# Three of seven block products in one PSUM bank each, sums shared out anew, and a shorter preparation, in a residual linear layer with LoRA

## The chip, the cores and the metric

The kernel runs on one core of a Trainium2 chip. The core has five engines with an instruction queue each: TensorE (matmuls, into PSUM only), VectorE, ScalarE, GpSimd and SyncE; SyncE and GpSimd start most DMAs. They wait for each other by semaphores alone. PSUM has 8 banks of 512 fp32 columns on 128 partitions. The metric is the device time of a whole execution in microseconds, the median of several runs: 734.03 us for the kernel before (three runs, 733.66 to 734.5).

## The reference

```python
# x: (128, 64, 1024) fp32; W: (1024, 1024); b: (1024,); itok: (128,) of 0..23
base_out = einsum('bti,oi->bto', x, W) + b
A = lora_As[itok]                       # (128, 1024, 16)
Bm = lora_Bs[itok]                      # (128, 16, 1024)
lora_h = einsum('bti,bir->btr', x, A)
lora_out = einsum('btr,bro->bto', lora_h, Bm)
out = x + base_out + lora_out * 2.0
```

So 8192 rows of 1024 pass through a dense 1024 x 1024 matrix, each batch of 64 rows gets a low-rank term of its own, and bias and x are added.

## The kernel before

The rows are cut into 64 tiles of 128 (two batches each), and two tiles form a *pair*; the kernel works through 32 pairs, one *window* each. The first two and the last two windows are written out, the others are a loop with two windows in its body.

**Seven products.** A pair of tiles is a 2 x 2 block matrix A (row tile by half of the 1024 inputs), W transposed is a 2 x 2 block matrix B. Instead of eight block products the kernel makes seven from sums of blocks: A11_B11, S1_T1, A12_B21, A22_T4 (the four *with LoRA's columns*: behind the 512 output columns of the right operand, TA_hi, stand 64 columns of LoRA's A), and S2_T2, S4_B22, S3_T3 (right operand TB_hi, no such columns). S1 to S4 are sums of blocks of x (`sum_x`), T1 to T4 sums of blocks of W, made once in the preparation. The outputs are C11 = A11_B11 + A12_B21, C12 = A11_B11 + S2_T2 + S1_T1 + S4_B22, C21 = A11_B11 + S2_T2 + S3_T3 + A22_T4, C22 = A11_B11 + S2_T2 + S3_T3 + S1_T1.

**Three matmuls for one.** Each operand is split into a rounded part (fp32r) and the rest, *hi* and *lo*; a product is x_hi by W_hi, x_hi by W_lo and x_lo by W_hi. A product has four steps (`step`, 128 of its 512 inputs each), and a step has these three, each in two halves of 256 output columns that go to two banks: six matmuls (L677, L681, L684). With LoRA's columns the second half is 320 or 288 wide.

**LoRA.** The extra columns give h, spread over the four products; ScalarE copies them out (`copy_h`, L403), VectorE adds, turns and splits them into hT (`h_split`, L515 to 534). In the middle of S4_B22, TensorE multiplies hT with B_split for three of the four outputs (`lora_rest`, L713); the fourth follows in the next window behind A11_B11 (`lora_22`). B_split also holds the bias.

**Order.** All queues are written out by hand in `window`. TensorE: A11_B11, fourth LoRA term of the pair before, S1_T1, A12_B21, A22_T4, S2_T2, S4_B22 with three LoRA terms in its middle, S3_T3. PSUM has four slots of two banks; A11_B11, S2_T2 and S3_T3 add up in one slot and are copied out in between (P1, U2, U3), S1_T1 and S4_B22 in another. ScalarE copies out and rounds x, A and B (`x_high`, `A_high`, `B_high`); VectorE turns x (`turn_x`), makes the sums, the lo parts (`x_low`, `A_low`, `B_low`), and four additions of an accumulator and a held copy (`sum_out`, L541). GpSimd adds x to a finished tile by an accumulating DMA and stores it; SyncE loads x, A and B a window or two ahead. In the last window x is loaded and added on VectorE.

**Preparation.** TensorE multiplies the identity with itself (`WARM_UP` times, L794) until W's first quarter is there, turns W block by block (`turn_W`, L773, two records for each fp32 matmul), and takes blocks off (`take_off`, L783, matmuls of 512 columns). ScalarE rounds each piece (`W_high`, L435), VectorE makes the rest (`W_low`, L630), and TensorE waits for both before it reuses a bank. Two operations on VectorE split the bias (L640, L643). GpSimd makes the sums and lo parts of the first x.

## Time and profile before

| | |
|---|---|
| median of three runs | 734.03 us (733.66 to 734.5) |
| profiled execution | 733.03 us, span 731.2 us |
| TensorE matmul busy | 722.1 us, 99%, 5828 records |
| VectorE busy | 584.1 us, 80% |
| ScalarE busy | 373.0 us, 51% |
| GpSimd busy | 107.6 us, 15% |
| DMA | 121.92 MB, 167 GB/s mean |

The span is what the trace covers; the execution's own time has 1.8 us around it. Busy time of matmuls overlaps, as each record is longer than the distance to the next, so the distance between starts tells what a matmul costs. In the time lines a row is: start, duration, engine, source line, operation, output<-inputs, shape, how many were merged, and in brackets how long the engine stood idle before it and who released it. On VectorE and ScalarE, too, the next instruction may start a little before the last has ended.

### The profile page before, as it was taken

The page shows a single profiled execution, that of the slowest core. Times are in us where ns is not written, and L with a number is a line of the kernel's source. Part 1 is how long each engine was busy: PE and PEld are TensorE (multiplying, and loading weights), DVE is VectorE, ACT ScalarE, POOL GpSimd, SP SyncE. Part 2 cuts the span into 40 slices and gives each one's busy share as a digit, 9 for nine tenths or more (in the row PEclk, how much of TensorE's full clock was granted, in tenths as well). Part 3 has the DMA queues.
Part 4 walks back from the last instruction along what each step waited for, and adds up shares of the span by engine and source line. Part 5 has one row for each costly group of instructions (what it writes and reads, how often), then busy time and mean ns, then how long its engine had stood idle before and what let it go on. Part 6 is the DMA issues. An engine that isn't in the chain of part 4 may idle for free.

```text
span 731.2 us, 18772 instructions
## 1 busy us (share of the span) xinstructions
PE 722.1 (99%) x5828; PEld 719.3 (98%) x5828; DVE 584.1 (80%) x971; ACT 373.0 (51%) x624; POOL 107.6 (15%) x148
## 2 busy tenths in 40 slices
PE   8899999999999999999999999999999999999997
PEld 8799999999999999999999999999999999999997
DVE  2997787788788788778778878778877878877874
ACT  4755554455555445555445555445555544555541
POOL 1701111011111011111101111101111110111110
PEclk9999999999999999999999999999999999999999
DMA  9438678789877879977778987787987787897853
GB/s 284 105 80 178 143 171 173 164 175 189 157 172 166 159 165 194 184 151 166 162 163 182 186 162 159 169 162 167 195 162 168 162 157 165 194 186 145 168 161 117
DMA packets 227817, 121.92 MB, mean 167 GB/s; under 512 B 206931, under 2 KB 207444, under 8 KB 227798
## 3 DMA queue, kind: packets, MB, share of 16 engines
q0 software_dynamic: 18000, 65.54, 39.2%
q1 hardware_dynamic: 209794, 56.13, 38.9%
q8 instruction: 10, 0.16, 0.1%
q14 instruction: 9, 0.07, 0.0%
q10 hardware_dynamic: 4, 0.01, 0.0%
HBM read 88.09 MB, written 33.55 MB: 166 GB/s over the span
## 4 chain that ended last, share of the span: by engine, by line
PE 97%; DVE 2%; ACT 0%; issue 0%; POOL 0%; POOLq 0%
PE acc L677 31%; PE acc L684 30%; PE acc L681 29%; PE acc L713 4%; PE acc L773 1%; PE acc L794 1%; DVE W_lo L630 1%; PE acc L783 0%; PE acc L764 0%; ACT TA_hi L435 0%; DVE TA_hi L504 0%; DVE B_split L643 0%; DVE B_split L640 0%; DVE x_turned L475 0%; DVE out_sb L600 0%
## 5 line engine op out<-in xcount | busy, mean ns | idle before, releaser
L681 PE MATMUL acc<-W_lo,x_hi 128*128 128x256 f32 x1784 | 357.1, 282 | 0.0
L681 PEld LDWEIGHTS acc<-W_lo,x_hi 128*128 128x128 f32 x1784 | 295.7, 196 | 0.0
L677 PE MATMUL acc<-TA_hi,x_hi 128*128 128x256 f32 (+1 forms) x1024 | 220.0, 296 | 0.9 <-DVE W_lo L630 0.9
L684 PE MATMUL acc<-TA_hi,x_lo 128*128 128x256 f32 (+1 forms) x1024 | 213.5, 289 | 0.0
L397 ACT COPY held<-acc 128x512 f32<-128x512 f32 x127 | 74.6, 587 | 203.9 <-PE acc L684 203.9
L677 PEld LDWEIGHTS acc<-TA_hi,x_hi 128*128 128x128 f32 x1024 | 167.7, 195 | 1.3 <-DVE W_lo L630 1.3
L684 PEld LDWEIGHTS acc<-TA_hi,x_lo 128*128 128x128 f32 x1024 | 161.0, 196 | 0.0
L541 DVE TENSOR_TENSOR out_sb<-acc,held 128x512 f32<-128x512 f32 x126 | 86.7, 688 | 83.9 <-PE acc L713 43.9
L684 PE MATMUL acc<-TB_hi,x_lo 128*128 128x256 f32 x760 | 153.2, 283 | 0.0
L677 PE MATMUL acc<-TB_hi,x_hi 128*128 128x256 f32 x760 | 153.0, 283 | 0.0
L390 ACT ACTIVATE B_split<-B_raw 32x2048 fp32r<-32x2048 f32 x64 | 122.6, 1916 | 0.8
L677 PEld LDWEIGHTS acc<-TB_hi,x_hi 128*128 128x128 f32 x760 | 120.3, 196 | 0.0
L684 PEld LDWEIGHTS acc<-TB_hi,x_lo 128*128 128x128 f32 x760 | 119.8, 195 | 0.0
L376 ACT ACTIVATE x_hi<-x_sum 128x512 fp32r<-128x512 f32 x96 | 60.2, 628 | 76.1 <-PE acc L684 75.9
L320 POOL DMA_DIRECT2D out_sb<-in_x x62 | 55.6, 897 | 240.9 <-DVE out_sb L541 240.0
L322 POOL DMA_DIRECT2D out<-out_sb x62 | 34.1, 549 | 350.1 <-DMA out_sb<-in_x 344.3
L490 DVE TENSOR_TENSOR x_lo<-x_turned,x_hi 128x512 fp32r<-128x512 f32 x125 | 83.2, 686 | 1.2 <-issue 0.3
L376 ACT ACTIVATE x_hi<-x_turned 128x512 fp32r<-128x512 f32 x128 | 81.2, 634 | 0.8
L475 DVE STREAM_TRANSPOSE x_turned<-x_blk 128x1024 f32<-128x1024 f32 x64 | 75.7, 1220 | 0.1
L511 DVE TENSOR_TENSOR B_split<-B_raw,B_split 32x2048 fp32r<-32x2048 f32 x32 | 73.0, 2281 | 2.6 <-ACT B_split L390 1.6
L490 DVE TENSOR_TENSOR x_lo<-x_sum,x_hi 128x512 fp32r<-128x512 f32 x93 | 63.6, 684 | 0.0
L403 ACT COPY h_parts<-acc 128x64 f32<-128x64 f32 x128 | 27.0, 211 | 51.7 <-PE acc L684 51.7
(66 smaller groups left out, 442.6 us busy)
## 6 DMA issues: line engine op xcount, KB each, us to landing
x_blk<-in_x SPq DMA_DIRECT2D x256, 128.0 KB, 5.8
out<-out_sb POOLq DMA_DIRECT2D x63, 512.0 KB, 3.7
out_sb<-in_x POOLq DMA_DIRECT2D x62, 512.0 KB, 6.2
A_raw<-in_L_cond_lora_As SPq DMA_DIRECT2D x128, 64.0 KB, 3.9
B_raw<-in_L_cond_lora_Bs SPq DMA_DIRECT2D x128, 64.0 KB, 2.1
W_lands<-in_L_cond_W SPq DMA_DIRECT2D x2, 1024.0 KB, 6.3
out_sb<-in_L_cond_W SPq DMA_DIRECT2D x1, 1024.0 KB, 6.3
held<-in_L_cond_W SPq DMA_DIRECT2D x1, 1024.0 KB, 8.7
```

Of the source, the lines that this page charges most:

```text
L320: pool.dma_start(out_sb[:, n], tile_of(x_tiles, p, n), accum_op=ALU.add).then_inc(added[n], 16)
L322: pool.dma_start(tile_of(out_tiles, p, n), out_sb[:, n]).then_inc(stored[n], 16)
L376: nc.scalar.activation(x_hi[:, i], x_source(i), ACT.Copy).then_inc(x_hi_done, 1)
L390: nc.scalar.activation(B_split[where:where + Q], B_raw[0:Q], ACT.Copy).then_inc(B_hi_done, 1)
L397: return nc.scalar.copy(held[:, HELD_OF[what]].rearrange("p (h o) -> p h o", h=2), slot(at)[:, :, 0:OQ])
L475: nc.vector.transpose(x_turned[:, n].rearrange("p u (r b) e -> p (u r) e b", r=NQ), x_blk[:, n].rearrange("p u r (a e) -> p (u r) e a", e= ...
L490: nc.vector.tensor_tensor(x_lo[:, i], x_source(i), x_hi[:, i].bitcast(F32), ALU.subtract).then_inc(x_lo_done, 1)
L511: nc.vector.tensor_tensor(B_split[Q:2 * Q], B_raw[0:Q], B_split[0:Q].bitcast(F32), ALU.subtract).then_inc(B_lo_done, 1)
L541: nc.vector.tensor_tensor(out_sb[:, n, first:first + OH].rearrange("p (h o) -> p h o", h=2), slot(at)[:, :, 0:OQ], held[:, HELD_OF[what]]. ...
L677: pe.matmul(acc[:, 2 * at + n, 0:OQ + n * h_columns], left(x_hi, i, kt), columns(i, kt, n, h_columns), start=first and kt == 0, stop=False ...
L681: pe.matmul(acc[:, 2 * at + n, 0:OQ], left(x_hi, i, kt), W_lo[:, i, kt, OQ * n:OQ * (n + 1)], start=False, stop=False, skip_group_check=no ...
L684: last = pe.matmul(acc[:, 2 * at + n, 0:OQ + n * h_columns // 2], left(x_lo, i, kt), columns(i, kt, n, h_columns // 2), start=False, stop= ...
```

## The change

The three products without LoRA's columns now write one bank each (S2_T2 and S3_T3 share bank 6, S4_B22 has bank 7) in matmuls of 512 columns; the second and fourth LoRA terms, which go to these banks, likewise. In the last window S2_T2 and S3_T3 keep halves of 256. A11_B11 and A12_B21 add up in one pair of banks, h columns included, so C11 comes from there by one copy on ScalarE, straight to the output tile, and P1 is the only other whole copy. VectorE adds P1 to S1_T1 (`sum_g`) and builds C12 and C21 in two additions each (`part_12`, `sum_12`, `part_21`, `sum_21`), C22 in one. In VectorE's window `turn_x` moves ahead of `sum_22`, and two `x_low` ahead of `h_split`. In the preparation the matmuls on the identity are 11, the bias's first operation lies behind the second W_low and its second behind the last W_low, and the first products wait for other pieces of W.

```diff
@@ -27,11 +27,14 @@
 
 S1, S3, S2, S4 = range(4)
 
-P1_OUT, P5_OUT, Y_H_OUT, V_H_OUT, U2_OUT, U3_OUT = range(6)
-COPIES = 6
+P1_OUT, P5_H_OUT, Y_H_OUT, V_H_OUT = range(4)
+COPIES = 4
+
+
+G_SUM, C12_PART, C12_SUM, C21_PART, C21_SUM, C22_SUM = range(6)
+SUMS = 6
 
 L11, L12, L21, L22 = range(4)
...
-    WARM_UP = 18
+    WARM_UP = 11
...
+        A_BANK, Z_BANK, V_BANK, X_BANK, S_BANK = 0, 2, 4, 6, 7
+
+        def two_banks(at):
+            return acc[:, at:at + 2, 0:OQ]
...
+        BANK_OF = {A11_B11: A_BANK, A12_B21: A_BANK, S1_T1: Z_BANK, A22_T4: V_BANK,
+                   S2_T2: X_BANK, S3_T3: X_BANK, S4_B22: S_BANK}
...
+            def copy_p1(p):
+                act.wait_ge(product_done, p * PRODUCTS + A11_B11 + 1)
+                if reused(p):
+                    act.wait_ge(sum_done, (p - 1) * SUMS + C21_PART + 1)
+                else:
+
+                    act.wait_ge(W_set, AT[A22_T4, 1] + 1)
+                nc.scalar.copy(halves(held[:, P1_HELD]), two_banks(A_BANK)).then_inc(copied, 1)
...
+            def copy_c11(p):
+
+                act.wait_ge(lora_done, p * 4 + L11 + 1)
+                if reused(p):
+                    act.wait_ge(stored[0], p * 16)
+                else:
+                    act.wait_ge(W_set, AT[A22_T4, 1] + 1)
+                nc.scalar.copy(halves(out_sb[:, 0, 0:OH]), two_banks(A_BANK)).then_inc(c11_done, 1)
 
             def window(p, b):
-                if exists(p - 1):
-                    u3_out(p - 1, 1 - b)
                 x_high(S3_T3, p)
-                copy_out(p, P1_OUT, A11_B11, X_OF[b], C11)
-                copy_h(p, A11_B11, X_OF[b], 0, 0).then_inc(copied, 1)
+                copy_p1(p)
                 B_high(p, 0)
-                copy_out(p, P5_OUT, S1_T1, Z, C22)
-                copy_h(p, S1_T1, Z, 1, 0).then_inc(copied, 1)
+                copy_h(p, S1_T1, 1, 0)
+                if exists(p + 1):
+                    x_high(A11_B11, p + 1)
                 B_high(p, 2 * Q)
                 if exists(p + 1):
-                    x_high(A11_B11, p + 1)
                     x_high(S1_T1, p + 1)
-                copy_h(p, A12_B21, Y_OF[b], 0, 1).then_inc(copied, 1)
+                copy_h(p, A12_B21, 0, 0)
                 if exists(p + 1):
                     x_high(A12_B21, p + 1)
-                copy_h(p, A22_T4, V, 1, 1).then_inc(copied, 1)
+                copy_h(p, A22_T4, 1, 1)
                 if exists(p + 1):
                     x_high(A22_T4, p + 1)
                     A_high(p + 1)
-                copy_out(p, U2_OUT, S2_T2, X_OF[b], C12).then_inc(copied, 1)
+                    x_high(S2_T2, p + 1)
+                if not is_last(p):
+                    copy_c11(p)
                 if exists(p + 1):
-                    x_high(S2_T2, p + 1)
                     x_high(S4_B22, p + 1)
...
+            def sum_g(p):
+
+                dve.wait_ge(copied, p * COPIES + P5_H_OUT + 1)
+                dve.wait_ge(product_done, p * PRODUCTS + S1_T1 + 1)
+                if reused(p):
+                    dve.wait_ge(sum_done, p * SUMS)
+                nc.vector.tensor_tensor(halves(held[:, G_HELD]), two_banks(Z_BANK), halves(held[:, P1_HELD]),
+                                        ALU.add).then_inc(sum_done, 1)
+
...
+            def part_12(p):
+                dve.wait_ge(product_done, p * PRODUCTS + S2_T2 + 1)
+                dve.wait_ge(sum_done, p * SUMS + G_SUM + 1)
+                if reused(p):
+                    dve.wait_ge(stored[0], p * 16)
+                nc.vector.tensor_tensor(out_sb[:, 0, OH:O], acc[:, X_BANK], held[:, G_HELD], ALU.add
+                                        ).then_inc(sum_done, 1)
...
+            def sum_12(p):
+                dve.wait_ge(product_done, p * PRODUCTS + S4_B22 + 1)
+                dve.wait_ge(lora_done, p * 4 + L12 + 1)
+                dve.wait_ge(sum_done, p * SUMS + C12_PART + 1)
+                nc.vector.tensor_tensor(out_sb[:, 0, OH:O], acc[:, S_BANK], out_sb[:, 0, OH:O], ALU.add
+                                        ).then_inc(sum_done, 1)
+
+            def part_21(p):
+                dve.wait_ge(product_done, p * PRODUCTS + S3_T3 + 1)
                 dve.wait_ge(copied, p * COPIES + P1_OUT + 1)
-                sum_out(p, C11, Y_OF[b], P1_OUT)
-
-            def sum_12(p, b):
-                dve.wait_ge(lora_done, p * 4 + L12 + 1)
-                dve.wait_ge(product_done, p * PRODUCTS + S4_B22 + 1)
-                dve.wait_ge(copied, p * COPIES + U2_OUT + 1)
-                sum_out(p, C12, Z, U2_OUT)
-
-            def sum_21(p, b):
+                if reused(p):
+                    dve.wait_ge(stored[1], p * 16)
+                nc.vector.tensor_tensor(out_sb[:, 1, 0:OH], acc[:, X_BANK], held[:, P1_HELD], ALU.add
+                                        ).then_inc(sum_done, 1)
+
+            def sum_21(p):
                 dve.wait_ge(lora_done, p * 4 + L21 + 1)
-                dve.wait_ge(copied, p * COPIES + U3_OUT + 1)
-                sum_out(p, C21, V, U3_OUT)
-
-            def sum_22(p, b):
+                dve.wait_ge(sum_done, p * SUMS + C21_PART + 1)
+                where = halves(out_sb[:, 1, 0:OH])
+                nc.vector.tensor_tensor(where, two_banks(V_BANK), where, ALU.add).then_inc(sum_done, 1)
+
+            def sum_22(p):
                 dve.wait_ge(lora_done, p * 4 + L22 + 1)
-                dve.wait_ge(copied, p * COPIES + P5_OUT + 1)
-                sum_out(p, C22, X_OF[b], P5_OUT)
-
...
+                dve.wait_ge(sum_done, p * SUMS + G_SUM + 1)
+                nc.vector.tensor_tensor(out_sb[:, 1, OH:O], acc[:, X_BANK], held[:, G_HELD], ALU.add
+                                        ).then_inc(sum_done, 1)
...
             def window(p, b):
-                if isinstance(p, int) and p == LAST:
-                    return last_window(b)
+                if is_last(p):
+                    return last_window()
                 if exists(p - 1):
-                    sum_21(p - 1, 1 - b)
+                    part_21(p - 1)
+                    sum_21(p - 1)
                 x_low(S3_T3, p)
+                turn_x(p + 1)
                 if exists(p - 1):
-                    sum_22(p - 1, 1 - b)
-                if exists(p + 1):
-                    turn_x(p + 1)
+                    sum_22(p - 1)
                 B_low(p)
-                if exists(p + 1):
-                    sum_x(p + 1)
-                    A_difference(p + 1)
+                sum_g(p)
+                sum_x(p + 1)
+                A_difference(p + 1)
+                x_low(A11_B11, p + 1)
+                x_low(S1_T1, p + 1)
                 h_split(p)
-                if exists(p + 1):
-                    for i in (A11_B11, S1_T1, A12_B21, A22_T4):
-                        x_low(i, p + 1)
-                    A_low(p + 1)
-                    x_low(S2_T2, p + 1)
-                sum_11(p, b)
-                if exists(p + 1):
-                    x_low(S4_B22, p + 1)
-                sum_12(p, b)
+                part_12(p)
+                x_low(A12_B21, p + 1)
+                x_low(A22_T4, p + 1)
+                A_low(p + 1)
+                x_low(S2_T2, p + 1)
+                sum_12(p)
+                x_low(S4_B22, p + 1)
...
             W_low(A11_B11, 1)
+            dve.wait_ge(bias_done, 1)
+            nc.vector.scalar_tensor_tensor(B_split[BIAS, 1], B_split[BIAS, 0].bitcast(F32), bias_part[BIAS, 0:1],
+                                           B_raw[BIAS, 0], ALU.mult, ALU.add).then_inc(bias_done, 1)
             W_low(S1_T1, 0)
             turn_x(0, [0])
             W_low(S1_T1, 1)
             turn_x(0, [1])
-            dve.wait_ge(bias_done, 1)
-            nc.vector.scalar_tensor_tensor(B_split[BIAS, 1], B_split[BIAS, 0].bitcast(F32), bias_part[BIAS, 0:1],
-                                           B_raw[BIAS, 0], ALU.mult, ALU.add).then_inc(bias_done, 1)
-            dve.wait_ge(bias_done, 2)
-            nc.vector.tensor_scalar(B_split[BIAS, 0], B_split[BIAS, 1].bitcast(F32), 1.0, None, ALU.mult
-                                    ).then_inc(bias_done, 1)
             W_low(S4_B22, 0)
...
+            dve.wait_ge(bias_done, 2)
+            nc.vector.tensor_scalar(B_split[BIAS, 0], B_split[BIAS, 1].bitcast(F32), 1.0, None, ALU.mult
+                                    ).then_inc(bias_done, 1)
...
-            def step(i, b, kt):
-                at = slot_of(i, b)
-                first = i in (A11_B11, S1_T1, A12_B21, A22_T4)
-                h_columns = 2 * RR if first else 0
+            def step(i, p, kt):
+                at = BANK_OF[i]
+                if i in TB_OF and not (is_last(p) and at == X_BANK):
+
+                    start = kt == 0 and i != S3_T3
+                    pe.matmul(acc[:, at], left(x_hi, i, kt), TB_hi[:, TB_OF[i], kt], start=start, stop=False,
+                              skip_group_check=True)
+                    pe.matmul(acc[:, at], left(x_hi, i, kt), W_lo[:, i, kt], start=False, stop=False,
+                              skip_group_check=True)
+                    return pe.matmul(acc[:, at], left(x_lo, i, kt), TB_hi[:, TB_OF[i], kt], start=False,
+                                     stop=kt == KH - 1, skip_group_check=True)
+                if at == X_BANK:
+                    at = Z_BANK
...
-            SPLIT = {A11_B11: AT[S3_T3, 0], S1_T1: AT[A22_T4, 0], A12_B21: AT[S3_T3, 1], A22_T4: AT[A22_T4, 1]}
+            SPLIT = {A11_B11: AT[S3_T3, 0], S1_T1: AT[S3_T3, 1], A22_T4: AT[A22_T4, 1]}
...
+                if at in (X_BANK, S_BANK):
+                    last = pe.matmul(acc[:, at], hT[:, n], B_split[:, n, OH * half:OH * (half + 1)],
+                                     start=False, stop=True, skip_group_check=True)
+                else:
+                    for q in range(2):
...
             def window(p, b):
                 if reused(p):
-                    pe.wait_ge(out_done, (p - 1) * 4 + C11 + 1)
-                product(A11_B11, p, b)
-                if reused(p):
-                    lora_22(p - 1, 1 - b)
-                    pe.wait_ge(out_done, (p - 1) * 4 + C12 + 1)
-                product(S1_T1, p, b)
-                if reused(p):
-                    pe.wait_ge(out_done, (p - 1) * 4 + C22 + 1)
-                product(A12_B21, p, b)
-                product(A22_T4, p, b)
+                    pe.wait_ge(c11_done, p)
+                product(A11_B11, p)
+                if reused(p):
+                    pe.wait_ge(sum_done, (p - 1) * SUMS + C21_PART + 1)
+                    lora(p - 1, 1, 1, X_BANK)
+                product(S1_T1, p)
                 pe.wait_ge(copied, p * COPIES + P1_OUT + 1)
-                product(S2_T2, p, b)
-                pe.wait_ge(copied, p * COPIES + P5_OUT + 1)
+                product(A12_B21, p)
+                if reused(p):
+                    pe.wait_ge(sum_done, (p - 1) * SUMS + C21_SUM + 1)
+                product(A22_T4, p)
+                if reused(p):
+                    pe.wait_ge(sum_done, (p - 1) * SUMS + C22_SUM + 1)
+                if is_last(p):
+                    pe.wait_ge(sum_done, LAST * SUMS + G_SUM + 1)
+                product(S2_T2, p)
 
                 def lora_rest():
                     pe.wait_ge(hT_done, p + 1)
                     pe.wait_ge(B_hi_done, p * 2 + 2)
                     pe.wait_ge(B_lo_done, p + 1)
-                    lora(p, 0, 0, Y_OF[b])
-                    lora(p, 0, 1, Z)
-                    lora(p, 1, 0, V)
-
-                product(S4_B22, p, b, lora_rest)
-                if isinstance(p, int) and p == LAST:
-                    pe.wait_ge(out_done, LAST * 4 + C11 + 1)
-                    lora(LAST, 1, 1, Y_OF[b], start=True)
-                pe.wait_ge(copied, p * COPIES + U2_OUT + 1)
-                if isinstance(p, int) and p == LAST:
-                    last_product(b)
+                    lora(p, 0, 0, A_BANK)
+                    lora(p, 0, 1, S_BANK)
+                    lora(p, 1, 0, V_BANK)
+
+                product(S4_B22, p, lora_rest)
```

VectorE in a steady window, from `B_low` to the start of `h_split` (before, then after; h_rows is the first output of the split, held the output of `sum_g`):

```order
L511 TENSOR_TENSOR B_split<-B_raw,B_split 32x2048 [waits lora_done,B_hi_done]
L484 TENSOR_TENSOR x_sum<-x_turned 128x512 [waits x_turned_done]
L484 TENSOR_TENSOR x_turned<-x_turned 128x512
L484 TENSOR_TENSOR x_sum<-x_sum,x_turned 128x512 [waits x_sum_done]
L484 TENSOR_TENSOR x_sum<-x_turned,x_sum 128x512 [waits x_sum_done]
L496 TENSOR_TENSOR A_raw<-A_raw 128x2x64 [waits A_loaded]
L519 TENSOR_REDUCE h_rows<-h_parts 64x2x16 [waits copied]
```

```order
L529 TENSOR_TENSOR B_split<-B_raw,B_split 32x2048 [waits lora_done,B_hi_done]
L560 TENSOR_TENSOR held<-acc,held 128x512 [waits sum_done,product_done,copied]
L502 TENSOR_TENSOR x_sum<-x_turned 128x512 [waits x_turned_done]
L502 TENSOR_TENSOR x_turned<-x_turned 128x512
L502 TENSOR_TENSOR x_sum<-x_sum,x_turned 128x512 [waits x_sum_done]
L502 TENSOR_TENSOR x_sum<-x_turned,x_sum 128x512 [waits x_sum_done]
L514 TENSOR_TENSOR A_raw<-A_raw 128x2x64 [waits A_loaded]
L508 TENSOR_TENSOR x_lo<-x_turned,x_hi 128x512 [waits product_done,x_hi_done]
L508 TENSOR_TENSOR x_lo<-x_sum,x_hi 128x512 [waits product_done,x_hi_done]
L537 TENSOR_REDUCE h_rows<-h_parts 64x2x16 [waits copied]
```

Three more operations stand between `B_low` and the split: the sum with P1, and two `x_low` for the next pair, which stood behind the split before.

TensorE around the LoRA terms in the middle of S4_B22 (before, then after; hT is h, turned and split):

```order
L677 MATMUL acc<-TB_hi,x_hi 128x256 x2
L681 MATMUL acc<-W_lo,x_hi 128x256 x2
L684 MATMUL acc<-TB_hi,x_lo 128x256 x2
L713 MATMUL acc<-B_split,hT 128x256 [waits B_lo_done,B_hi_done,hT_done]
L713 MATMUL acc<-B_split,hT 128x256 x5
```

```order
L717 MATMUL acc<-TB_hi,x_hi 128x512
L719 MATMUL acc<-W_lo,x_hi 128x512
L721 MATMUL acc<-TB_hi,x_lo 128x512
L769 MATMUL acc<-B_split,hT 128x256 [waits B_lo_done,B_hi_done,hT_done]
L769 MATMUL acc<-B_split,hT 128x256
L764 MATMUL acc<-B_split,hT 128x512
L769 MATMUL acc<-B_split,hT 128x256 x2
```

Each pair of 256 is one of 512, and so is the middle LoRA term; the wait for hT stands where it stood.

## Rows read from the trace of the kernel before

**Rows 1.** The page: busy time and share by engine, granted clock, chain by engine.
```profile
PE 722.1 (99%) x5828; PEld 719.3 (98%) x5828; DVE 584.1 (80%) x971; ACT 373.0 (51%) x624; POOL 107.6 (15%) x148
...
PEclk9999999999999999999999999999999999999999
...
PE 97%; DVE 2%; ACT 0%; issue 0%; POOL 0%; POOLq 0%
```

**Rows 2.** Time line of TensorE, 300 to 322 us (start, us, engine, line, operation).
```profile
299.96 0.43 PE L677 MATMUL acc<-TA_hi,x_hi 128*128 128x256 f32 x2
...
305.99 0.40 PE L677 MATMUL acc<-TB_hi,x_hi 128*128 128x256 f32 x2
...
310.30 0.88 PE L713 MATMUL acc<-B_split,hT 128*128 128x256 f32 x6
...
315.33 0.43 PE L677 MATMUL acc<-TA_hi,x_hi 128*128 128x256 f32 x2
```

**Rows 3.** Time line, 0 to 35 us: matmuls of 512 columns.
```profile
12.96 0.39 PE L783 MATMUL acc<-W_lo,minus_ident 128*128 128x512 f32 x1
...
13.43 0.39 PE L783 MATMUL acc<-W_lo,minus_ident 128*128 128x512 f32 x1
...
28.02 0.39 PE L783 MATMUL acc<-W_lo,minus_ident 128*128 128x512 f32 x1
...
29.84 0.39 PE L783 MATMUL acc<-W_lo,minus_ident 128*128 128x512 f32 x1
```

**Rows 4.** Time line of VectorE, 296 to 320 us (one window).
```profile
300.30 2.28 DVE L511 TENSOR_TENSOR B_split<-B_raw,B_split 32x2048 fp32r<-32x2048 f32 x1
302.62 0.69 DVE L484 TENSOR_TENSOR x_sum<-x_turned 128x512 f32<-128x512 f32 x1
...
305.28 0.28 DVE L496 TENSOR_TENSOR A_raw<-A_raw 128x128 f32<-128x128 f32 x1
306.43 0.81 DVE L519 TENSOR_REDUCE h_rows<-h_parts 64x32 f32<-64x128 f32 x2 [0.87 <-ACT h_parts L403]
...
309.43 0.69 DVE L490 TENSOR_TENSOR x_lo<-x_turned,x_hi 128x512 fp32r<-128x512 f32 x1
310.03 0.69 DVE L490 TENSOR_TENSOR x_lo<-x_sum,x_hi 128x512 fp32r<-128x512 f32 x1
...
318.95 0.69 DVE L541 TENSOR_TENSOR out_sb<-acc,held 128x512 f32<-128x512 f32 x1 [1.44 <-PE acc L713]
```

**Rows 5.** Time line of ScalarE, 296 to 320 us.
```profile
297.56 1.92 ACT L390 ACTIVATE B_split<-B_raw 32x2048 fp32r<-32x2048 f32 x1
...
306.19 0.21 ACT L403 COPY h_parts<-acc 128x64 f32<-128x64 f32 x1 [1.58 <-PE acc L684]
```

**Rows 6.** Time line, 0 to 35 us, all engines: the preparation.
```profile
1.52 5.71 PE L794 MATMUL acc<-ident 128*128 128x128 f32 x36 [1.52 <-POOL ident L328]
...
17.51 3.85 PEld L773 LDWEIGHTS acc<-ident,out_sb 128*128 128x128 f32 x32 [1.32 <-DMA out_sb<-in_L_cond_W]
...
19.70 1.03 ACT L435 ACTIVATE TB_hi<-acc 128x1024 fp32r<-128x1024 f32 x1 [1.37 <-PE acc L773]
...
21.44 1.65 DVE L643 TENSOR_SCALAR B_split<-B_split 2x1024 fp32r<-2x1024 f32 x1
...
23.13 2.35 DVE L630 TENSOR_TENSOR W_lo<-acc,TB_hi 128x1024 fp32r<-128x1024 f32 x2
...
24.40 0.19 PEld L783 LDWEIGHTS acc<-TA_hi,minus_ident 128*128 128x128 f32 x1 [1.16 <-DVE W_lo L630]
...
33.98 0.54 PE L677 MATMUL acc<-TA_hi,x_hi 128*128 128x256 f32 x2 [0.88 <-DVE W_lo L630]
```

**Rows 7.** Time line of VectorE, 30 to 62 us: its first window.
```profile
37.58 0.69 DVE L490 TENSOR_TENSOR x_lo<-x_turned,x_hi 128x512 fp32r<-128x512 f32 x1 [0.27 <-issue]
...
46.59 0.81 DVE L519 TENSOR_REDUCE h_rows<-h_parts 64x32 f32<-64x128 f32 x2 [0.52 <-ACT h_parts L403]
```

**Rows 8.** Time line of TensorE, 33.5 to 60 us: the first window's LoRA terms.
```profile
50.46 0.88 PE L713 MATMUL acc<-B_split,hT 128*128 128x256 f32 x6
```

142 lines of the change are left out of this document (68 added, 74 removed).

## The prediction, made before the changed kernel ran

> **What bounds the kernel now.** I read the page's first part, then its chain of waits, then three time lines of one steady window (TensorE, VectorE, ScalarE), and at last the time line of the start. The first two say that TensorE is busy 99% of 731.2 us and that 97% of the chain lies on it, while VectorE is busy 80% and ScalarE 51% [rows 1]. So an edit that only moves work on the other engines is worth nothing until one of them comes late; what counts is how long TensorE takes for one instruction after another.
>
> A window is one pair of row tiles; there are 32. In TensorE's time line [rows 2] the last two of the four products with LoRA's columns (eight steps of six matmuls) run from 299.96 to 305.99: 0.754 us a step. The next 18 pairs of 256-column matmuls (S2_T2 and half of S4_B22) run from 305.99 to 310.30, 0.2394 us a pair. From 310.30 to 315.33 there are three LoRA terms (0.71) and 18 pairs more at 0.240. No row has a bracket with idle time: each matmul starts when the one before lets it. So two matmuls of 256 columns cost 0.240 us, each 106.7 ns of columns (256 at 2.4 GHz, the upper of the clock's two levels, which is granted throughout [rows 1]) and about 13 ns on top.
>
> **The change, part by part.** *Matmuls of 512.* The three products without LoRA's columns, and two of the four LoRA terms, now write one bank in one matmul where two halves went into two banks. Matmuls of 512 columns exist in the kernel of before: the preparation subtracts with them. From 28.02 to 29.84 eight of them follow one another, 227.5 ns each; soon after a wait, from 12.96 to 13.43, two take 235 [rows 3]. Like the 256 they show their columns (213.3 ns) and some 14 on top, so joining two removes one such addition: 240 - 227.5 = 12.5 ns a pair (5 ns by the slower rows, and nothing if the x operands made the addition grow with the columns, which no row of 512 has). I take 12.5, from the longest run in a row.
>
> Count of pairs: 31 windows have 36 each (three products, four steps, three pairs), 1116. In the last window S2_T2 and S3_T3 stay with 256, so 12 more. LoRA's second term comes 32 times, its fourth 31 times in this form. Sum 1191, of which 18 lie ahead of the LoRA terms of the first window and are lost there (below). 1173 x 12.5 ns = 14.7 us. For a steady window it is 38 x 12.5 = 0.475 us.
>
> *VectorE's two extra additions.* TensorE can profit only if nobody else becomes late. Adding up the output takes six additions a window where it took four. One costs 0.60 us from start to start (309.43 to 310.03) [rows 4]. VectorE's 584.1 us [rows 1] are 18.25 a window, and become 19.5 of some 21.2: it still fits, so the order decides. TensorE waits for VectorE where it hides least: in the middle of S4_B22 it needs hT, which VectorE makes in "h split". I lay the new window out from its first matmul at 0. The four first products and the LoRA term end at 16 x 0.754 + 0.23 = 12.29. S2_T2 takes 12 x 0.2275 = 2.73, half of S4_B22 1.37; so hT is wanted at 16.38. The h columns are ready 0.44 after A22_T4's end (305.99 in rows 2, the first reduction at 306.43 in rows 4, after ScalarE's small copy [rows 5]), so at 12.73. Now VectorE's side. B_low waits for ScalarE's first B_high, which waits for the fourth LoRA term at 3.24 and ends, with 0.3 for the signal, 0.2 behind the copy of P1 and its own 1.92 [rows 5], at about 5.7. Then follow B_low 2.32, the new sum 0.60, four sums of x 2.66, A's difference 0.28, two x_low moved ahead 1.20 [rows 4]: 12.8. The split takes 3.00 (306.43 to 309.43) and ends at 15.8. So it hides, with 0.6 us to spare; in the kernel of before it was 0.9 (309.43 against the LoRA terms at 310.30). What is behind it on VectorE (part 12 at 15.8, two x_low, A_low, x_low, the sum of C12 at about 18.9, x_low) ends near 20.1, and the next window's first sum cannot start before 21.5. The other waits of TensorE have microseconds: P1's copy ends near 3.9 and is wanted at 6.3; part 21 ends at 1.0 and is wanted at 3.0; C22's sum ends at 5.5 and is wanted at 12.3; part 12 ends at 16.4 and is wanted at 18.4.
>
> *ScalarE* goes from four whole and four small copies a window to two and three; it is half idle [rows 1]. Its copy of C11 starts at about 17 behind the first LoRA term and is wanted by the next window at 21.2. GpSimd's queue (add x, store) gets tile 0 about 1.6 us ahead of the window's end, and tile 1 some 1.3 later (C22's sum came 3.6 behind the window's first matmul, 318.95 [rows 4] after 315.33 [rows 2], and now comes at 4.9); with 15% busy [rows 1] I cost this, and SyncE's loads that follow the moved transposes, at nothing. If a store came late, a sum into that tile would wait first.
>
> *Preparation.* Eleven in place of 18 matmuls on the identity take away 14 of 36 records, which begin at 1.52. That brings the first turning of W forward by up to 1 us, but TensorE stands still until the third quarter of W lands at 17.51 [rows 6], so nothing is left of it. The bias's operations stood on VectorE ahead of the W_low at 23.13, though ScalarE had its piece ready at 20.73 (19.70 + 1.03), and TensorE waited 1.16 us for it at 24.40 [rows 6]. Now the first of them lies in an earlier gap, the second behind all W_low. So that wait goes, and the following operations move ahead by about 1.0 us (bounds 0 and 1.16): the first product starts near 33.0 in place of 33.98.
>
> That gain is then spent. The second bias operation stands just ahead of the first window on VectorE. W_low ended at 37.31 (37.58 less a wait of 0.27) [rows 7], now at 36.3. The operation takes 1.65 at most (21.44 [rows 6], with GpSimd working beside it) and at the least the 0.60 of a 512-column one; I take 1.3, nearer to its own row. So the window begins on VectorE at 37.6 (36.9 to 38.0). From there to the split the kernel of before took 9.01 us, 0.52 of it waiting [rows 7]; now 8.49 + 0.60 + 1.20 = 10.29, and the split 3.00. hT comes at 50.9 (50.2 to 51.3), and TensorE stands still for it, since S2_T2 and half of S4_B22 end by 33.0 + 12.06 + 4.10 = 49.2. In the kernel of before the LoRA terms started at 50.46 [rows 8]. So at this point nothing is gained and 0.4 us lost (0.3 gained to 0.8 lost), in one stall of about 1.7 us. Behind it VectorE has the rest of the window to catch up.
>
> **Sum.** -14.7 + 0.4 = -14.3 us. The profiled execution took 733.03 us (span 731.2 and 1.8 around it), so 718.7 for a profiled one. The three timed runs lie 1.0 higher (median 734.03), so I write 719.7. With 5 ns a pair it would be 734.0 - 5.9 + 0.8 = 729; with no stall at the start and 1 ns a pair more, 717.8.
>
> **Rivals.** *A, the columns and not the instruction cost the 13 ns.* Then 512 columns from x take nearer to 240 and the change is worth nothing on TensorE. For it: the only 512 rows have one stationary operand throughout, and in these products it changes. Against it: the steps with LoRA's columns have 96 columns more on six matmuls and take 754 against 720 ns [rows 2], 0.35 ns a column, below the 0.469 that 120 ns for 256 would ask. Nothing saved gives 734.4. In between, 2.5 of the 13 ns could belong to the instruction: 1173 x 2.5 = 2.9 us saved, 731.5. The Trainium skill, "TensorE: Matmul & The Clock Gate", section "Back-to-back issue gap", has it so, with 262 cycles for 256 columns and 518 for 512; but the 109 ns that this gives for 256 are not what the trace has, 120. A in both forms: 7%.
>
> *B, slower: VectorE sets the window's pace at hT.* Place: the split in front of the LoRA terms. It has 0.6 us. Were it 1.1 us later than I lay out, each of the 30 steady windows would lose 0.5, as much as it gains; from there on the kernel is slower. For it: with 19.5 of 21.2 us VectorE has little room, and a signal of its own sums costs about 0.1 each time. Against it: B_low's start hangs on TensorE and ScalarE, and what follows it are five rows that I can add up. At 1.4 us late the stall is 0.8 a window, 24 us: 719.7 + 24 = 744. I give 5%. Late by 0.7 to 1.0 costs 3 to 12 us and ends between 723 and 732: 8%.
>
> *C, the preparation's microsecond stays,* since the second bias operation takes 0.60 and the first window's VectorE chain is shorter than I added: 33.98 - 33.0 = 1.0 and the 18 pairs' 0.2 are kept, 719.7 - 1.6 = 718.1. It can't be told from the forecast by the time alone: it is part of it.
>
> **How the numbers follow.** The forecast, C in it, has 78%, with its own range 717 to 722. A 7%, VectorE slightly late 8%, B 5%, and 2% for a 512 quicker than its rows here. The range to hold 8 in 10 is 716.5 to 724: the forecast's own and the near part of the slightly late case. Two runs can be told apart from 0.2%, 1.5 us, on. Faster: forecast, slightly late, the quicker 512 and part of A, 89%. Same: most of A, 5%. Slower: B and a remnant of A, 6%.
>
> **What would show it.** TensorE's records fall from 5828 by 1191 + 14 to 4623; rows of 512 columns start 227 ns apart, 18 of them from S2_T2's first to the LoRA terms in 4.10 us; LoRA terms of two windows lie 21.2 us apart (21.65 before). One bracket of idle time of about 1.7 us stands before the first LoRA terms, and none before later ones. I am wrong if the 512 start 235 ns or more apart, or if TensorE's idle rows before the LoRA terms name hT in every window.

## The result and the profile after

The changed kernel takes 728.45 us (median of ten runs, 726.01 to 732.31) against 734.07: ratio 0.993, 95% interval 0.9914 to 0.9946. It is faster by 0.7%, where 719.7 us (716.5 to 724.0) was predicted: 5.6 us of a forecast 14.3. The profiled run is the fastest of the ten; the two slowest, 732.07 and 732.31 us, have a mean granted clock of 0.994, the others 0.998 to 1.0.

Between the two profiled executions the span falls from 731.2 to 724.2 us, so by 7.0. The page's first part, clock and chain, as the counterpart of [rows 1]:

```profile
PE 714.5 (99%) x4623; PEld 664.6 (92%) x4623; DVE 625.1 (86%) x1035; ACT 343.0 (47%) x528; POOL 106.1 (15%) x149
...
PEclk9999999999999999999999999999999999999999
...
PE 94%; DVE 2%; SPq 1%; DMA 1%; issue 1%; ACT 0%; POOL 0%; DVEq 0%; POOLq 0%
```

TensorE issues the 4623 records that were counted, still bounds the kernel, and has the upper clock. So the missing time is in the distance from matmul to matmul. TensorE's time line of one window, as the counterpart of [rows 2]:

```profile
293.18 0.40 PE L764 MATMUL acc<-B_split,hT 128*128 128x512 f32 x1
...
302.47 0.39 PE L717 MATMUL acc<-TB_hi,x_hi 128*128 128x512 f32 x1
...
306.66 0.40 PE L769 MATMUL acc<-B_split,hT 128*128 128x256 f32 x2
...
307.36 0.40 PE L717 MATMUL acc<-TB_hi,x_hi 128*128 128x512 f32 x1
...
311.60 0.43 PE L729 MATMUL acc<-TA_hi,x_hi 128*128 128x256 f32 x2
...
314.62 0.40 PE L764 MATMUL acc<-B_split,hT 128*128 128x512 f32 x1
```

From 302.47 to 306.66 there are 18 matmuls of 512 columns: 233 ns each. From 307.36 to 311.60 there are 18 more: 235.5 each. The pair they replace took 239.4 and 240 [rows 2]. So a pair gains 4.5 to 6.6 ns, not 12.5, and the fourth LoRA terms (L764) of two windows are 21.44 us apart, not 21.2 (21.65 before).

VectorE's time line of that window, as the counterpart of [rows 4]:

```profile
295.89 2.28 DVE L529 TENSOR_TENSOR B_split<-B_raw,B_split 32x2048 fp32r<-32x2048 f32 x1 [0.26 <-ACT B_split L402]
...
302.92 0.82 DVE L537 TENSOR_REDUCE h_rows<-h_parts 64x32 f32<-64x128 f32 x2
...
305.46 0.42 DVE L551 SCALAR_TENSOR_TENSOR hT<-h_turned,hT 32x256 fp32r<-32x256 f32 x1
```

The window's first matmul starts at 290.17. B_low starts 5.72 behind it (laid out: 5.7), the split 12.75 (12.8), hT is ready at 305.88, 15.7 behind it (15.8). TensorE wants it at 306.66, so 0.8 us are spare (0.6 was laid out).

The start, as the counterpart of [rows 6 to 8], from the time lines of TensorE and VectorE:

```profile
16.51 4.04 PE L827 MATMUL acc<-ident,out_sb 128*128 128x128 f32 x32 [0.84 <-DMA out_sb<-in_L_cond_W]
...
31.96 0.55 PE L729 MATMUL acc<-TA_hi,x_hi 128*128 128x256 f32 x2 [0.80 <-DVE W_lo L670]
...
35.33 0.79 DVE L695 TENSOR_SCALAR B_split<-B_split 2x1024 fp32r<-2x1024 f32 x1
...
49.35 0.50 PE L769 MATMUL acc<-B_split,hT 128*128 128x256 f32 x2 [0.87 <-DVE hT L551]
```

The first product starts 2.0 us earlier than before. The only wait for hT in the whole trace stands at 49.35, and its matmul starts 1.1 us ahead of the 50.46 of [rows 8]. The last matmul of after, and below it that of before, in TensorE's time line:

```profile
719.07 0.28 PE L818 MATMUL acc<-TB_hi,x_lo 128*128 128x256 f32 x1
```
```profile
726.86 0.28 PE L764 MATMUL acc<-TB_hi,x_lo 128*128 128x256 f32 x1
```

The 7.0 us thus have three parts. To the first LoRA terms: 1.1 gained. From there to the last matmul: 669.72 in place of 676.40, 6.7 gained. From it to the end of the span: 5.1 in place of 4.3, 0.8 lost. In both traces the span ends 3.1 us after GpSimd's store of the last pair's first tile has landed; from its start to its landing this store takes 3.5 us in after (717.53 to 721.04) and 2.9 in before (725.21 to 728.09). Why it takes longer was not tested. For the three parts the prediction had 0.4 lost, 14.7 gained and nothing. 6.7 over its 1173 pairs is 5.7 ns a pair.

### The profile page after: what moved, and what is told of

The parts are those of the page before. It is cut to its first block, busy times and chain, and to the rows that moved or that the text cites. A ratio compares the mean times of both kernels' runs of the same rounds, so it can differ in the third digit from the quotient of the medians.

```text
span 724.2 us, 16199 instructions
## 1 busy us (share of the span) xinstructions
PE 714.5 (99%) x4623; PEld 664.6 (92%) x4623; DVE 625.1 (86%) x1035; ACT 343.0 (47%) x528; POOL 106.1 (15%) x149
## 4 chain that ended last, share of the span: by engine, by line
PE 94%; DVE 2%; SPq 1%; DMA 1%; issue 1%; ACT 0%; POOL 0%; DVEq 0%; POOLq 0%
PE acc L729 18%; PE acc L735 17%; PE acc L732 16%; PE acc L717 12%; PE acc L721 12%; PE acc L719 12%; PE acc L769 2%; PE acc L764 2%; SPq L258 1%; PE acc L827 1%; DMA out_sb<-in_L_cond_W 1%; PE acc L818 0%; DVE W_lo L670 0%; POOL x_lo L366 0%; DVE B_split L529 0%
## 5 line engine op out<-in xcount | busy, mean ns | idle before, releaser
L732 PE MATMUL acc<-W_lo,x_hi 128*128 128x256 f32 x1032 | 205.6, 281 | 0.0
L732 PEld LDWEIGHTS acc<-W_lo,x_hi 128*128 128x128 f32 x1032 | 176.8, 195 | 0.0
L729 PEld LDWEIGHTS acc<-TA_hi,x_hi 128*128 128x128 f32 x1024 | 172.5, 195 | 4.6 <-DVE W_lo L670 1.2
L717 PE MATMUL acc<-TB_hi,x_hi 128*128 128x512 f32 x376 | 149.1, 396 | 0.0
L721 PE MATMUL acc<-TB_hi,x_lo 128*128 128x512 f32 x376 | 148.9, 396 | 0.0
L719 PE MATMUL acc<-W_lo,x_hi 128*128 128x512 f32 x376 | 148.4, 395 | 0.0
L721 PEld LDWEIGHTS acc<-TB_hi,x_lo 128*128 128x128 f32 x376 | 73.1, 194 | 15.3
L717 PEld LDWEIGHTS acc<-TB_hi,x_hi 128*128 128x128 f32 x376 | 73.6, 196 | 12.0
L719 PEld LDWEIGHTS acc<-W_lo,x_hi 128*128 128x128 f32 x376 | 73.2, 195 | 11.9
L583 DVE TENSOR_TENSOR out_sb<-acc,held 128x512 f32<-128x512 f32 x31 | 21.5, 692 | 47.2 <-PE acc L721 47.2
```

Of the source, the lines that this page charges most:

```text
L717: pe.matmul(acc[:, at], left(x_hi, i, kt), TB_hi[:, TB_OF[i], kt], start=start, stop=False, skip_group_check=True)
L719: pe.matmul(acc[:, at], left(x_hi, i, kt), W_lo[:, i, kt], start=False, stop=False, skip_group_check=True)
L721: return pe.matmul(acc[:, at], left(x_lo, i, kt), TB_hi[:, TB_OF[i], kt], start=False, stop=kt == KH - 1, skip_group_check=True)
L729: pe.matmul(acc[:, at + n, 0:OQ + n * h_columns], left(x_hi, i, kt), columns(i, kt, n, h_columns), start=start, stop=False, skip_group_che ...
L732: pe.matmul(acc[:, at + n, 0:OQ], left(x_hi, i, kt), W_lo[:, i, kt, OQ * n:OQ * (n + 1)], start=False, stop=False, skip_group_check=True)
```

## The experiments

**again: the kernel after, unaltered, measured once more.**

> The changed kernel once more, unaltered, to see whether its spread (726.0 to 732.3 us) lies in the start, in the windows or in the clock. If the windows differ from run to run, LoRA terms of neighbouring windows lie other than 21.42 us apart; if the start does, the first LoRA terms begin other than at 49.35 us while the windows stay. Expected from the start: a time of 728 to 729 with the first LoRA terms one to two microseconds later and the 512 at the same 234 ns.

728.71 us (726.75 to 733.07), ratio 0.9941 (0.9921 to 0.9961): the result stands. Its profiled execution took 729.3 where the first took 726.01, and 0.8 us of that is the first wait for hT (49.35 there, 50.12 here). The bias's second operation, which stands ahead of it on VectorE, takes 1.63 us there in place of 0.79. The rest lies in the windows: 21.51 us between fourth LoRA terms (294.80 to 316.31 in TensorE's time line) against 21.44, throughout the trace, at the same granted clock (0.999) and with no wait. The second bias operation, and one window of TensorE:

```profile
35.25 1.63 DVE L695 TENSOR_SCALAR B_split<-B_split 2x1024 fp32r<-2x1024 f32 x1
```
```profile
291.77 0.43 PE L729 MATMUL acc<-TA_hi,x_hi 128*128 128x256 f32 x2
...
304.14 0.40 PE L717 MATMUL acc<-TB_hi,x_hi 128*128 128x512 f32 x1
...
313.28 0.43 PE L729 MATMUL acc<-TA_hi,x_hi 128*128 128x256 f32 x2
```

The four products with LoRA's columns, and the fourth LoRA term among them, take 12.37 us up to the first matmul of 512 of S2_T2 (12.30 in after: 290.17 to 302.47); the rest of the window, with the other matmuls of 512, takes 9.14 (9.13: 302.47 to 311.60). So the matmuls of 512 run alike in both, and the products that the change left alone differ. Which of the two a run takes, no experiment explains.

**contig: the 128 columns of x made neighbours, by strided writes.** A matmul's stationary operand is a quarter of x_hi or x_lo, of which it takes every second element (the halves e of an interleaved layout). Here x_hi and x_lo are stored the other way:

```diff
-        x_hi = sb("x_hi", [P, PRODUCTS, UH, P, E], F32R)
+        x_hi = sb("x_hi", [P, PRODUCTS, UH, E, P], F32R)
...
-                nc.scalar.activation(x_hi[:, i], x_source(i), ACT.Copy).then_inc(x_hi_done, 1)
+                nc.scalar.activation(part_of(x_hi, i), x_source(i), ACT.Copy).then_inc(x_hi_done, 1)
...
-                return part[:, i, kt // E, :, kt % E]
+                return part[:, i, kt // E, kt % E]
```

> The changed kernel with the two halves of x's operands stored so that the 128 columns of a stationary operand lie next to each other (before: every second element). Theory 1, the stride of the stationary operand makes a matmul of 512 columns 234 ns in place of 227.5: then 227 to 228 ns here, the window falls from 21.42 to about 21.2 us and the time by 6 to 8 us, to 718 to 722. Theory 2, values that change (or other engines' traffic) make it: still 233 to 235.5 ns and 726 to 729 us.

744.0 us (743.05 to 748.48), ratio 1.0145 (1.0122 to 1.0168). The distance did fall to 227 ns (median of all rows of 512), but the kernel is slower. The rows that say why: the waits of TensorE's loads, a row of its time line, and two groups of instructions (ScalarE, VectorE; count, busy us, mean ns):

```profile
PEld acc L772 <- DVE hT L554: 29.9, 31, 3.8
```
```profile
316.41 0.50 PE L772 MATMUL acc<-B_split,hT 128*128 128x256 f32 x2 [0.44 <-DVE hT L554]
```
```profile
L391 ACT ACTIVATE x_hi<-x_turned 128x512 fp32r<-128x512 f32 x92 | 107.3, 1167 | 35.2 <-PE acc L724 35.2
```
```profile
L511 DVE TENSOR_TENSOR x_lo<-x_turned,x_hi 128x512 fp32r<-128x512 f32 x90 | 97.7, 1125 | 0.0
```

Writing each pair of neighbours to two places 512 bytes apart takes ScalarE 1167 ns instead of 634 and VectorE 1125 instead of 683. That makes hT late: TensorE's loads wait for it in 31 windows, 29.9 us in all (its matmuls, of which some still run meanwhile, 16.9). It is the prediction's rival B, come true in another kernel.

**before_contig: the same storage in the kernel before.**

> The kernel before with the same storage of x's operands. Theory 1: the matmuls of 256 columns without LoRA's columns, 120 ns each, come to about 117 (what the first ones behind a switch show), a window from 21.65 to about 21.4 us, the time to about 726. Theory 2: 120 ns and 734 us.

756.22 us (754.91 to 756.6), ratio 1.0296. The strided writes cost what they cost above (1159 and 1143 ns), and TensorE waits for VectorE's sums in 31 windows, 12.0 us in all; the pairs of 256 stay at 120 ns a matmul. The 117 ns and 726 us of theory 1 missed: at 256 columns the layout of the stationary operand brings nothing.

**bench: the distance by itself.** Ahead of the windows of after, with the other engines nearly idle, four stretches of 48 matmuls of 512 columns, in one execution.

```diff
+            stretch(x_values, 48)
+            stretch(same_identity, 48)
+            stretch(dense, 48)
+            stretch(x_values, 48)
```

> The changed kernel with four stretches of 48 matmuls of 512 columns between preparation and first window, into a bank that is opened anew later: x's operand (every second element) as stationary, then the negative identity (neighbouring elements), then a dense block of W (neighbouring elements), then x's operand again; all with the same moving operands, and the other engines idle from about the second stretch on. Theory 1 (stride): 234, 227, 227, 234 ns. Theory 2a (values that are not zero): 234, 227, 234, 234. Theory 2b (traffic of other engines): 234 at most in the first, 227 in the last three. The time grows by about 45 us.

TensorE's time line, one row for each stretch and the first product behind them:

```profile
35.82 14.03 PE L875 MATMUL acc<-W_lo,x_hi 128*128 128x512 f32 x48 [4.49 <-DVE W_lo L670]
49.69 11.05 PE L875 MATMUL acc<-W_lo,minus_ident 128*128 128x512 f32 x48
60.57 11.04 PE L875 MATMUL acc<-W_lo,TB_hi 128*128 128x512 f32 x48
71.45 11.36 PE L875 MATMUL acc<-W_lo,x_hi 128*128 128x512 f32 x48
82.66 0.43 PE L729 MATMUL acc<-TA_hi,x_hi 128*128 128x256 f32 x2
```

From start to start: 10.88 us for 48 on the identity and on a block of W, 226.7 ns each; 11.21 for x, 233.5. (The first stretch began at a granted clock of 0.50, the lower level of 1.2 GHz, behind 4.5 us without work; the other three have 1.00.) So the 6.8 ns belong to x as the stationary operand and need no traffic by others. That the operand changes from matmul to matmul is not it: W's blocks change too.

**strides: the step alone.** Blocks of W as the stationary operand, read with a step of 1, 2 and 4 elements; two sizes, in one execution of the kernel turned below, at a granted clock of 1.00.

```diff
+            def every(k, stride):
+                return TB_hi[:, 0, k % KH, 0:stride * P:stride]
```

> The kernel turned with eight stretches of 48 matmuls ahead of its windows, with their results dropped: on the identity, then with W's low parts as the moving operand of 512 columns and a block of W as the stationary one, read with a step of 1, of 2 and of 4 elements, the same three with 256 columns, and step 1 with 512 again. Theory 1 (the step of the stationary operand slows its load, and a load of a matmul of 512 columns does not lie quite hidden): 227 ns at step 1, 233 at step 2, 233 or more at step 4; at 256 columns 120 ns or more at every step, so that a pair gains nothing from the layout. Rival (it is not the step but x's values or its place in SBUF): 227 ns at all three steps of 512 columns.

TensorE's time line (L879, L881, L883: 512 columns at step 1, 2, 4; L885, L887, L889: 256 columns likewise; L891: as L879), and below it the loads of the stationary operand in three of the stretches (busy us, mean ns):

```profile
51.75 11.04 PE L879 MATMUL acc<-W_lo,TB_hi 128*128 128x512 f32 x48
62.63 11.37 PE L881 MATMUL acc<-W_lo,TB_hi 128*128 128x512 f32 x48
73.83 11.44 PE L883 MATMUL acc<-W_lo,TB_hi 128*128 128x512 f32 x48
85.11 5.92 PE L885 MATMUL acc<-W_lo,TB_hi 128*128 128x256 f32 x48
90.86 5.92 PE L887 MATMUL acc<-W_lo,TB_hi 128*128 128x256 f32 x48
96.62 11.36 PE L889 MATMUL acc<-W_lo,TB_hi 128*128 128x256 f32 x48
107.83 11.06 PE L891 MATMUL acc<-W_lo,TB_hi 128*128 128x512 f32 x48
```
```profile
L883 PEld LDWEIGHTS acc<-W_lo,TB_hi 128*128 128x128 f32 x48 | 11.4, 310 | 0.0
...
L881 PEld LDWEIGHTS acc<-W_lo,TB_hi 128*128 128x128 f32 x48 | 9.3, 193 | 1.9
L879 PEld LDWEIGHTS acc<-W_lo,TB_hi 128*128 128x128 f32 x48 | 9.0, 188 | 1.9
```

The distances, each from two starts over 48:

| step | 512 columns | 256 columns |
|---|---|---|
| 1 | 226.7 ns | 119.8 ns |
| 2 | 233.3 ns | 120.0 ns |
| 4 | 235.0 ns | 233.5 ns |

It is the step, in one and the same data: 6.6 ns at 512 columns from step 1 to 2, nothing at 256. Hence two matmuls of 256 cost 240 at step 1 and 2, and joining them saves 13 ns at step 1 but 6.7 at step 2. At step 4 the distance of 256 nearly doubles. A load's record alone does not say when: at step 1 it lasts 188 ns, and matmuls of 256 still follow one another every 119.8. The Trainium skill, "SBUF — State Buffer", section "Door 1: The DMA port swizzle", says that SBUF has lines of 16 bytes and that full bandwidth needs at least two accesses to a line. For step 4 (one fp32 in each line) the trace agrees: 310 ns a load against 188. At step 2 (two in each) that rule would have it free; the trace shows 193 against 188, and 6.6 ns a matmul. How the longer load lengthens the distance is not shown; that the step does, is.

**turned: neighbours without strided writes.** VectorE's transposition, which walks x in steps anyway, now puts the two halves apart; all copies and differences behind it run straight through.

```diff
-        x_turned = sb("x_turned", [P, 2, U, P, E])
+        x_turned = sb("x_turned", [P, 2, U, E, P])
...
-                    nc.vector.transpose(x_turned[:, n].rearrange("p u (r b) e -> p (u r) e b", r=NQ),
-                                        x_blk[:, n].rearrange("p u r (a e) -> p (u r) e a", e=E)
+                    nc.vector.transpose(x_turned[:, n].rearrange("p u e (r b) -> p (u e r) b", r=NQ),
+                                        x_blk[:, n].rearrange("p u r (a e) -> p u e r a", e=E)
```

(x_sum, x_hi, x_lo and the matmuls' left operand as in contig.)

> The kernel after, with the halves of x turned so that the 128 columns of a matmul's stationary operand lie next to each other from VectorE's transposition on (the transposition walks its input in the other order; the copies of ScalarE and the differences of VectorE read and write straight through, unlike in the run contig). Theory 1 (the stationary operand's stride sets the pitch of the 512-column matmuls, as bench showed): 512-column matmuls 227 ns apart instead of 233 to 235.5, 38 a window, so 0.22 to 0.32 us a window less and 721 us (719 to 723) for the median against 728.5 of after; x_hi stays at 634 ns and x_lo at 686 ns, hT is in time in the steady windows. Rival (a strided walk costs VectorE here as the strided writes did in contig): the transposition takes 2 us or more instead of 1.24, two of them a window make hT late, and the time is at or above 729 us.

718.5 us (718.32 to 718.97), ratio 0.9792 (0.9779 to 0.9804) to before, 10 us under after: faster than both kernels, and a little under the 719 to 723 that was expected. Its time line of TensorE, and the transposition's group of instructions (min/median/max ns):

```profile
290.41 0.39 PE L764 MATMUL acc<-B_split,hT 128*128 128x512 f32 x1
...
299.68 0.39 PE L717 MATMUL acc<-TB_hi,x_hi 128*128 128x512 f32 x1
...
303.77 0.40 PE L769 MATMUL acc<-B_split,hT 128*128 128x256 f32 x2
...
311.60 0.39 PE L764 MATMUL acc<-B_split,hT 128*128 128x512 f32 x1
```
```profile
L493 DVE STREAM_TRANSPOSE x_turned<-x_blk x64: 1201/1236/1248, 15.5 to 672.5; 128x1024 f32<-128x1024 f32 x64
```

18 matmuls in 4.09 us, 227.2 ns each; a window of 21.19 us; the transposition's median of 1236 ns is that of after. The distance and the window are what the prediction said of the changed kernel (4.10 and 21.2). From the first LoRA terms to the last matmul (49.34 to 711.70) it takes 662.36 us, 14.0 less than before, where the prediction had 14.7. The saving of 0.25 us on 21.44, 31 times, is 7.8 us; the spans differ by 7.5. The medians differ by more, 10: after's profiled run is the fastest of its ten, and on the 21.51 us that the traces of again and no_prep show, 31 times 0.32 make 9.9.

**before_turned: that layout in the kernel before.**

> The kernel before with the layout of the run turned alone: the 128 columns of the stationary operand next to each other, the products still in two matmuls of 256 columns. Theory 1 (the layout is worth something only where one matmul covers all 512 columns; before_contig kept 120 ns a matmul of 256): 240 ns a pair as before, 733 to 734 us, so that the 10 us between after and turned belong to the two edits together. Rival (the layout speeds every matmul): pairs of 233 ns or less, about 1800 pairs shortened by 6 ns, 723 us or less.

733.88 us (733.09 to 735.9), ratio 1.0001 (0.9992 to 1.001): nothing. With 734.06 before, 728.45 after and 718.5 for both edits all four combinations are measured: the layout is worth nothing alone and 10 us with matmuls of 512; the whole change is worth 5.6 us without it and 15.4 with it.

**prep_only, bias_only, no_prep: the preparation.** The first has the preparation of after in the kernel before; the second only its moved bias operations, still with 18 matmuls on the identity; the third is after with the preparation of before.

```diff
-    WARM_UP = 18
+    WARM_UP = 11
```

> The kernel before with the preparation of after alone: 11 matmuls on the identity instead of 18, and the bias's two operations in their new places. Theory 1 (the prediction's: the first product starts about 1 us earlier, and in the kernel before the first window has 0.5 to 0.9 us to spare ahead of its LoRA terms, so most of it is kept): 733.4 us, that is 0.5 to 1.0 us under before, or 0.1%. Rival (the quarter of W that lands last sets the start, and the seven matmuls lay in its shadow): the same time as before, within 0.2 us.

732.0 us (731.11 to 733.65), ratio 0.9979 (0.9971 to 0.9988): 1.9 us, where 0.5 to 1.0 was expected. TensorE and VectorE in its time lines:

```profile
32.15 0.54 PE L677 MATMUL acc<-TA_hi,x_hi 128*128 128x256 f32 x2 [0.96 <-DVE W_lo L630]
```
```profile
19.73 1.23 DVE L630 TENSOR_TENSOR W_lo<-acc,TB_hi 128x1024 fp32r<-128x1024 f32 x1
```

The low part that came at 23.13 [rows 6] comes 3.4 us earlier, and the first product 1.8 us earlier.

> The kernel before with the bias's two operations in their new places on VectorE, and still 18 matmuls on the identity. Theory 1 (the two operations lay 3.0 us long on VectorE ahead of the low parts for which the 25th microsecond's matmuls wait, and their move is what brought the 2 us of prep_only): that wait of 0.97 us goes, first product 1 to 2 us earlier, 732 us (731.5 to 733). Rival (the seven matmuls fewer brought it): first product and time as before, 733.3 to 734 us.

732.29 us (731.93 to 733.23), ratio 0.9981 (0.9972 to 0.9989): 1.8 us, nearly all of it. So the two operations of the bias were what the preparation waited for, and the seven matmuls fewer show no gain beyond the intervals. Its first product starts at 32.85, though in its profiled execution the third quarter of W even landed later than in [rows 6]:

```profile
17.92 4.04 PE L773 MATMUL acc<-ident,out_sb 128*128 128x128 f32 x32 [1.32 <-DMA out_sb<-in_L_cond_W]
```

> The kernel after with the preparation of before: 18 matmuls on the identity and the bias's two operations in their old places; the products of after. Theory 1 (the prediction's: in after the earlier start is spent by the wait of the first window's LoRA terms for hT, 0.87 us in its trace): first product about 1 us later, that wait near zero, the time equal to after's within 1 us, 728.5 us (727.5 to 729.5). Rival (the preparation's gain reached the end): 1.0 to 2.0 us above after, 729.5 to 730.5.

731.63 us (729.2 to 731.8), ratio 0.9959 (0.9946 to 0.9971): some 3 us above after, more than even the rival said. TensorE's time line, two stretches (length, then busy us of PE, PEld, DVE, ACT and POOL, then the granted clock), and a row of VectorE:

```profile
25.25 0.50 PE L837 MATMUL acc<-TA_hi,minus_ident 128*128 128x512 f32 x1 [2.13 <-DVE W_lo L670]
...
52.98 0.50 PE L769 MATMUL acc<-B_split,hT 128*128 128x256 f32 x2 [1.31 <-DVE hT L551]
```
```profile
26.00:28.00 2.00, 2.00 (x13) 1.92 (x13) 1.92 (x3) 1.51 (x2) 1.84 (x3) 0.70 0.71 161
28.00:30.00 2.00, 2.00 (x9) 1.90 (x9) 1.29 (x2) 0.51 (x2) 1.92 (x2) 0.50 0.85 192
```
```profile
39.78 0.69 DVE L508 TENSOR_TENSOR x_lo<-x_turned,x_hi 128x512 fp32r<-128x512 f32 x1 [1.39 <-POOL x_lo L366]
```

Behind the old place of the bias's operations TensorE waits 2.13 us at 25.25 (0.97 in the kernel before, at the same place); after this wait the clock falls to its lower level, 1.2 GHz, between 26 and 30 us. By the two granted clocks that costs up to 1.6 us, an estimate (0.30 and 0.50 of 2 us each), which the kernel before does not have. The wait for hT at the first LoRA terms is there as well, 1.31 us, but behind another one: VectorE begins its first window only at 39.78, after 1.39 us for GpSimd's x_lo. So this run does not tell whether after's own wait is made by its earlier start. By the medians the preparation is worth 1.9 us in the kernel before and 3.2 in the kernel after; how much of the 3.2 is the clock, was not separated.

## Why the prediction missed

**"Matmuls of 512": the term was mis-sized.** It took 12.5 ns a pair from the preparation's rows [rows 3], where the stationary operand is the identity, stored in a row. In the products it is x, of which a matmul takes every second element, and there a pair gives 5.7 (6.7 us over 1173; in again, where the products with LoRA's columns are longer, only 4.2 us remain from the first LoRA terms to the last matmul). The step that failed is "I take 12.5, from the longest run in a row": those rows agree with the operation in columns, engine and type, but not in the layout of the operand that is loaded. bench and strides show the cause, turned shows the size: with neighbours, 227.2 ns and the predicted window. The lower bound of 5 ns a pair was written down, with 729 us for it, but had no chance of its own, and the range ended at 724. That it lies so near is luck: it came from rows of the identity soon after a wait, not from the step. (Such rows also show that the step is not all: in before, six matmuls on the identity from 31.32 to 32.71 are 231.7 ns apart; why was not tested.)

Of the 8.75 us between the forecast and the median, 8.0 are this term, 0.8 the end of the span and 1.4 the step from the profiled to the timed runs; the start gives 1.5 back.

**Rival A** named the right row as weak ("the only 512 rows have one stationary operand throughout, and in these products it changes") with the wrong reason: in strides the operand changes at every matmul and step 1 gives 226.7. Its argument against, 0.35 ns a column in the steps with LoRA's columns, holds for the columns; but the extra of the layout comes at 512 columns and not at 256, so those steps of 256 to 320 columns did not show it. The Trainium skill, "TensorE: Matmul & The Clock Gate", section "Back-to-back issue gap", has 518 cycles (216 ns) for 512 columns of one matmul by itself. The trace does not agree: 226.7 ns is the least distance of 512 columns in strides.

**"VectorE's two extra additions"** was right to 0.1 us at B_low, the split and hT; there is no wait for hT behind the first window, and B did not come. ScalarE's and GpSimd's parts show no wait of TensorE either.

**"Preparation"**: the wait of 24.40 [rows 6] went, as said. The first product was to start near 33.0 and starts at 31.96. By bias_only nearly the whole gain hangs on the bias's operations; the 1.0 of the sum came from TensorE's one wait, while the low part behind them moved by 3.4 us. In the same profiled execution the third quarter of W landed 1.0 us earlier (TensorE starts on it at 16.51), but the time of that load differs from execution to execution (5.4 to 6.8 us in twelve of them, 5.4 or 5.5 in nine, of both kernels), so it is probably not the change's. The second bias operation took 0.79 us in after and 1.63 in again (taken: 1.3, bounds 0.60 and 1.65). The stall before the first LoRA terms is there, 0.87 and 1.62 us (forecast: 1.7), and instead of 0.4 lost 1.1 and 0.3 are gained. So "That gain is then spent" nearly holds in again, where 0.3 remain of 2.1 us, and was wrong by half in the profiled run of after, where 1.1 remain of 2.0; the two differ by 0.84 us in this one operation. What rival C described, a short second operation and a gain that stays, is what came in the second case.

**The 1.0 us for timed runs** is what profiled and timed runs differ by in the kernel before: in one comparison its runs with a mean granted clock of 1.0 took 733.14 to 733.37 and those with 0.998 or 0.999 took 733.61 to 734.43. For after, that difference is 2.4. Windows of 21.51 instead of 21.44 to the end would make it, 31 times 0.07 or 0.08; that the median run has them is not shown, as it left no trace.

## What to carry to other kernels

A duration is taken over from another place of the trace only with the layout of every operand, the stationary one's step above all. When a pair of matmuls is joined, look whether the 128 columns that are loaded lie side by side; if not, give them that order where an engine walks in steps anyway (here the transposition, at no cost), not where it would have to start to (the copies and differences, at 1.6 to 1.8 times the time). And a small operation in the preparation is judged by what waits behind it on its engine, not by the one wait that the bottleneck shows.

## What the runs showed of the hardware

- fp32r matmuls back to back, each with its own load of 128 columns: 226.7, 233.3 and 235.0 ns for 512 columns at a step of 1, 2 and 4 elements in the stationary operand; 119.8, 120.0 and 233.5 ns for 256.
- Writes of fp32 in which neighbours go to two places 512 bytes apart: ScalarE's copy of 128x512 1167 ns instead of 634, VectorE's difference 1125 instead of 683. The transposition read in another order of blocks costs nothing.
- One kernel at one granted clock (0.999) has windows of 21.44 or 21.51 us in two traces, throughout; the products with LoRA's columns make the difference (12.30 or 12.37 us), the matmuls of 512 do not. With x at a step of 1 five runs agree within 0.1%. Why is open.
